# The products of values between two products of scores, and one copy on VectorE, in slots without maxima

### What is the reference?

```python
ada = silu(cond) @ w_ada + b_ada                 # shift, scale, gate, twice
h = ln(x) * (1 + scale_a) + shift_a
q, k, v = split_heads(h @ w_qkv + b_qkv)         # 16 heads of 9
attn = softmax(q @ k.T * 9 ** -0.5)              # 512 x 512 per head
x = x + gate_a * (merge_heads(attn @ v) @ w_proj + b_proj)
h = ln(x) * (1 + scale_f) + shift_f
# layer 0: top-2 gates over 4 experts, gelu(h @ w1 + b1) @ w2 + b2
# layer 1: gelu(h @ w_fc1 + b_fc1) @ w_fc2 + b_fc2
x = x + gate_f * mlp(h)
```

### What does the change do?

Two things are changed, both only in the slots without maxima, of which each layer has six. The products of values of the slot before are issued ahead of the fourth product of scores instead of behind it. The copy of the seventh group's output out of PSUM, in slot (7,1), is an instruction of VectorE at the end of that slot in its program, where it was one of ScalarE. The eighth group's copy was VectorE's already.

```diff
@@ VectorE @@
                 g, k = finishes(stage)
-                if k == 1 and kind == "tail":
+                if k == 1 and (kind == "tail" or unit_of(stage) is None):
 
                     gn = HG * stage[1] + g
                     dve.wait_ge(p_used, NT * (gn + 1))
@@ ScalarE @@
                 g, k = finishes(stage)
-                if k == 1 and kind == "slot":
+                if k == 1 and kind == "slot" and unit_of(stage) is not None:
                     gn = HG * stage[1] + g
                     act.wait_ge(p_used, NT * (gn + 1))
                     if gn >= 2:
@@ TensorE @@
                 u = unit_of(stage)
                 for k4 in range(NT):
+                    if kind == "slot" and k4 == NT - 1 and u is None:
+                        _, n0, g, k = stage
+                        second(n0, *((g, k - 1) if k else (g - 1, NT - 1)))
                     if u is not None:
                         n, p = stage[1] + u // NH, u % NH // 2
                         b = n % B
@@ TensorE @@
-                if kind == "slot" and (g or k):
+                if kind == "slot" and (g or k) and u is not None:
                     second(n0, *((g, k - 1) if k else (g - 1, NT - 1)))
```

### What does the profiler show before the change?

The page is one execution under the profiler, slowest core; times in us unless marked ns, Lnnn a source line. Parts: engine busy times, 40 slices in busy tenths (PEclk is TensorE's granted clock), DMA queues, the critical chain, the costliest instruction groups (busy, mean ns, idle before and its releaser), DMA issues.

```text
span 405.8 us, 6383 instructions
## 1 busy us (share of the span) xinstructions
PE 353.0 (87%) x2087; PEld 156.6 (39%) x2087; DVE 297.2 (73%) x845; ACT 217.8 (54%) x441; POOL 108.9 (27%) x202
## 2 busy tenths in 40 slices
PE   8799979888878888999999987839898888887996
PEld 5445322222222333685846625503132222322555
DVE  7971888999998755273498166796989998972733
ACT  2344127798878765406154230236778887786330
POOL 5409995886554000000000001111144221110000
PEclk9899998999999998999999999977999999999999
DMA  7034763256313000000001430000342000000001
GB/s 192 9 83 106 184 132 77 74 152 186 90 36 93 3 0 2 0 2 1 2 0 41 117 107 0 2 0 0 83 121 65 2 3 0 3 0 2 1 2 58
DMA packets 20491, 20.62 MB, mean 51 GB/s; under 512 B 6613, under 2 KB 17322, under 8 KB 20458
## 3 DMA queue, kind: packets, MB, share of 16 engines
q1 hardware_dynamic: 14366, 17.23, 15.8%
q0 software_dynamic: 4448, 2.14, 2.8%
q10 hardware_dynamic: 1644, 0.85, 0.7%
HBM read 15.84 MB, written 4.14 MB: 49 GB/s over the span
## 4 chain that ended last, share of the span: by engine, by line
PE 48%; DVE 40%; issue 5%; DMA 3%; ACT 2%; SPq 1%; DVEq 0%; ACTq 0%
DVE nmax L1058 22%; PE bank L1422 11%; PE bank L1406 8%; PE bank L1280 6%; PE bank L1450 4%; PE bank L1432 3%; PE bank L1487 2%; PE bank L1409 2%; DVE hN L750 2%; DVE hN L790 2%; PE bank L1469 2%; ACT prob L1230 1%; DMA Qs<-mT 1%; PE bank L1363 1%; PE bank L1329 1%
## 5 line engine op out<-in xcount | busy, mean ns | idle before, releaser
L1058 DVE TENSOR_REDUCE nmax<-bank 128x1 f32<-128x512 f32 x256 | 162.8, 681 | 29.8 <-PE bank L1450 29.1
L1230 ACT ACTIVATE prob<-bank 128x512 f32<-128x512 f32 x256 | 133.4, 602 | 37.2 <-PE bank L1469 30.0
L1450 PE MATMUL bank<-Ks,Qs 54*128 54x512 bf16 x256 | 83.3, 390 | 22.5 <-DVE nmax L1058 19.9
L1469 PE MATMUL bank<-Qs,Ks 56*128 56x512 bf16 x256 | 83.4, 391 | 10.4 <-ACT prob L1230 6.1
L658 POOL DMA_DIRECT2D Qs<-mT x32 | 17.6, 552 | 204.2 <-ACT mT L1237 204.2
L1280 PE MATMUL bank<-prob,Va 128*32 128x512 f32 x512 | 71.5, 634 | 0.1
L1211 ACT ACTIVATE big<-bank 128x512 f32<-128x512 f32 (+1 forms) x46 | 27.4, 597 | 58.8 <-PE bank L1409 58.8
L1450 PEld LDWEIGHTS bank<-Ks,Qs 54*128 54x128 bf16 x256 | 19.6, 94 | 94.0 <-DVE nmax L1058 75.3
L1422 PE MATMUL bank<-w,big 128*128 128x144 f32 (+1 forms) x320 | 43.8, 303 | 2.2 <-DVE nmax L1058 2.2
L1422 PEld LDWEIGHTS bank<-w,big 128*128 128x128 f32 (+1 forms) x320 | 37.5, 189 | 7.6 <-DVE nmax L1058 2.8
L1406 PE MATMUL bank<-hTb,w 128*128 128x512 f32 x72 | 37.0, 595 | 0.0
(11 more groups left out here) (178 smaller groups left out, 443.9 us busy)
## 6 DMA issues: line engine op xcount, KB each, us to landing
qk_parts<-prob SPq DMA_DIRECT2D x8, 192.0 KB
mod<-modulation SPq DMA_DIRECT2D x5, 288.0 KB, 4.3
Ks<-qk_parts SPq DMA_DIRECT2D x12, 108.0 KB
Qs<-qk_parts SPq DMA_DIRECT2D x24, 54.0 KB
Qs<-qk_parts SPq DMA_DIRECT2D x36, 36.0 KB
w<-in_L_cond_w_dram SPq DMA_DIRECT2D x3, 432.0 KB, 4.2
w<-in_L_cond_w_dram SPq DMA_DIRECT2D x4, 288.0 KB, 3.3
qk_parts<-staged SPq DMA_DIRECT2D x4, 192.0 KB
```

The source lines that it names most:

```text
L1058: V.tensor_reduce(nmax[:, half, q * NT + tile:q * NT + tile + 1], bank[:, :], AX.X, ALU.max, negate=True).then_inc(s_free, 1)
L1230: A.activation(probs[:, k % 2, j ^ 1, :], bank[:, :], ACT.Exp, scale=SCALE).then_inc(t_free, 1)
L1450: M.matmul(bank[:, :], Qs[b][rows, p, tile * P:(tile + 1) * P], Ks[b][rows, p, :], start=True, stop=True).then_inc(s_full, 1)
L1469: M.matmul(bank[:, :], Ks[b][rows, p, k * P:(k + 1) * P], Qs[b][rows, p, :], start=True, stop=True).then_inc(t_full, 1)
```

### How long did it take before?

| | |
|---|---|
| time, median of 3 runs | 408.16 us (407.77 to 408.87) |
| the profiled execution's own time | 407.91 us |
| its span | 405.8 us |
| TensorE matmul busy | 353.0 us (87%) |
| VectorE busy | 297.2 us (73%) |
| ScalarE busy | 217.8 us (54%) |
| L1280, products of values | x512, mean 634 ns, 71.5 us busy |
| L1469, products of scores | x256, mean 391 ns, 83.4 us busy |
| L1230, exponentials | x256, mean 602 ns, 133.4 us busy |
| chain that ended last | PE 48%, DVE 40%, issue 5%, DMA 3%, ACT 2% |

### What did the forecast say?

Slots without maxima were taken as bound by ScalarE's exponentials and VectorE's layer-norm chain for the first batch row. Twice 2.9 us per layer gave 5.8 us, so 413.9 us, 8 times in 10 between 412.2 and 416.0.

### What happened to the run time?

The edit cost 4.4% of the run time.

| | before | after |
|---|---|---|
| time, median | 408.51 us (4 runs) | 426.52 us (4 runs, 422.5 to 430.07) |
| ratio to before | | 1.0443 (95% interval 1.0392 to 1.0495) |
| profiled execution's own time, span | 407.91, 405.8 us | 430.07, 428.3 us |
| mean granted TensorE clock | 0.974 | 0.912 |

The kernel became 18 us slower.

The account below looks back on a forecast made before the run.

Parts of the forecast that it names:

- The copy holds back the norm: On VectorE after slot (7,1), the seventh group's copy waits for slot (6,3)'s products of values, starting the norm's statistics 3.3 us later.
- The size of this part: Per layer, the late norm shifts the transposes and slots (7,2) and (7,3), costing 2.8 to 3.0 us after 0.5 returns.
- The products of values of slot (6,3) were to start when that slot's exponentials end: In slot (6,3), start put at 358.92, less about 0.3 won before, 358.6; statistics then at about 360.5.
- 0.5 us was to come back by the new order: Behind the delayed turn, the products' new order was to return about 0.5 us of the shift per layer.
- The clock: Behind TensorE's longer idle time, a lower granted clock may add a microsecond.
- The gaps of 0.33 us: ScalarE idles before a slot's exponentials, three gaps per layer; moving products of values ahead of the fourth score product closes most.
- The 0.92 us ahead of slot (7,3): Wait before slot (7,3), of which the products' new order was to help 0.5 us.
- Nothing from ScalarE's freed copy: Removing ScalarE's own copy of the seventh group gains nothing, since ScalarE waits for the turn anyway.

### Why was the prediction right in its direction and wrong in its size?

Forecast were 413.9 us, in a range of 412.2 to 416.0; 426.5 us were measured. The main cause is the place of the seventh group's copy in VectorE's program, ahead of the layer norm: with the full change and only the norm run ahead of that copy, the time was 406.4 us, 0.999 of before. The cost of that place comes in two parts, of which the forecast had one: the norm is late (6 to 9 us), and TensorE, left idle meanwhile, then runs at half clock for about 20 us in each layer (9 to 12 us).

- **The copy holds back the norm: right, and shown.** Queued norm work does not advance in slots without maxima, so it stands behind the copy, which waits for the products of values of slot (6,3). The statistics start 3.64 us later (6.96 instead of 3.32 us after slot (6,2) begins in the second layer); 3.3 was forecast. With the copy moved alone the time was 1.042 of before. With the norm run ahead of the copy, which stayed on VectorE, it was 0.999. So the place costs and the engine does not. In the profile VectorE did nothing for 3.48 us ahead of the copy, and the statistics, with no idle time of their own ahead of them, began 0.61 us after the copy's start. The Trainium skill, "TensorE: Matmul & The Clock Gate", section "Architectural detail: the array is 16× 32×32, not 1× 128×128", calls VectorE a strict FIFO. The trace agrees: nothing passed the waiting copy.
- **The size of this part: right in kind, somewhat too small.** The forecast was 2.9 us per layer, 5.8 in all (408.16 and 5.8 add up to 414.0, where 413.9 was written). With 44 unused products per layer keeping TensorE busy during the wait, all else as in the change, 414.5 us were measured against 408.3 of before: 6.3 us by the medians, about 9 by the ratio of 1.0223 (1.0138 to 1.0308), and 7.5 by the two profiles from slot (6,2) of the first layer to the end, 3.8 of them in the second layer. Two steps of the sum were off. The products of values of slot (6,3) were to start when that slot's exponentials end; in the profile of the change these end at 371.32, and the products start at 371.83, behind a score product that waits for the same exponentials. And 0.5 us was to come back by the new order: with TensorE kept busy the transposes began 3.8 us later than before and the last copy 3.5 us later, so 0.2 us came back.
- **The clock: the term that failed.** The forecast was that a lower granted clock "may add a microsecond". It added 12.0 us by the medians, 426.5 less 414.5, the difference between the change with and without the idle time; 12.2 by the two profiles from slot (6,2) of the first layer to the end, and about 9 by the ratios. In the second layer alone it is 61.70 - 55.77 = 5.9 us from slot (6,2) to the end. The profile shows TensorE idle from 375.5 to 380.2 us, a clock of 0.51 in 378 to 380, 0.50 until 398 and 1.00 again from 400; products of values there take 1.93 us where they took 1.06. The two levels are 1.2 and 2.4 GHz. The delay had been counted as a shift of the work behind it at unchanged durations. The profile before had the warning: its clock was at 0.50 from 153 to 156 us, behind a wait of 1.2 us after a thin stretch, and products of values (16 matmuls) took 3.46 us there and 2.21 in the second layer. In the second layer the clock halved with the full change and with the copy moved alone, where TensorE stood idle for 4.6 and 4.9 us. It stayed at 1.00 from slot (6,2) to 400 us in the profiles of the four kernels without that idle time: before, the products moved alone, the norm first, and TensorE kept busy. The first layer is less clean, as every kernel has a drop there: 20 us at half clock with the full change, but also 3 before, 3 with TensorE kept busy, 7 with the norm first and 17 with the products moved alone. The same page of the Trainium skill, Part 1, says that half rate is the array's idle state and that activity releases it. The trace agrees on the first half of this, as the clock fell while TensorE had nothing to do; it came back only after some 18 us of work.
- **The gaps of 0.33 us: wrong.** They were to close when the products of values moved ahead of the fourth score product. With the products moved alone the time was 1.0035 of before (0.9976 to 1.0094), 0.5 us less in the second layer. The count left out that the third score product also waits for the previous slot's last exponential. That product, the products of values and the fourth score product take 1.7 us in a row, more than the three exponentials that hide them (1.57 us), so the gap moved to the fourth exponential (0.40 us). The 0.92 us ahead of slot (7,3) did shrink to 0.31, but 0.33 us opened within slot (7,2).
- **Nothing from ScalarE's freed copy: right.** With the norm first and the copy on VectorE the second layer's end took 51.69 us, with the copy on ScalarE 51.41.

How the two parts share the loss is known to a few us only: the full change was timed on another occasion than the four experiments, and runs of before alone spread from 403 to 418 us. Both parts come from the one misplaced instruction, since with the norm first the time is that of before and neither the delay nor the drop stands in the second layer.

### What carries over to other kernels?

An instruction moved to another engine brings its wait with it, and everything behind it in that engine's program waits too: look up what is still queued there before moving it, and put it behind work that is already ready. When a change leaves TensorE idle for some microseconds, price what follows at the lower clock as well; here that put 9 to 12 us on top of a loss of 6 to 9. A gap ahead of an engine closes only if the whole sequence that feeds it got shorter: reordering three products around the same wait moved it from the first exponential to the fourth.

### What did the runs show of the hardware that was not expected?

With 4.6 us without work TensorE fell to half clock and stayed there for 20 us in either layer, though it was busy for most of them (1.84 of 2 us at 380 to 382, 1.94 at 396 to 398). With the copy moved alone the idle time was longer, about 4.9 us, and the clock was back after some 10 us in the second layer, and after some 7 in the first, where it fell once more from 156 to 159. What decides this was not settled.

The clock can also fall without such a wait: with the products moved alone it was 0.63 in 144 to 146 us and 0.50 until 161, with no idle time of TensorE over 0.6 us in the four microseconds ahead of it, and the first layer's stretch took 23.25 us where it took 19.95 with the norm first. The mean granted clock also differs between executions of one program: the kernel before had 0.983 in its run of 402.99 us and 0.938 in its run of 417.62. So a difference of one microsecond needs many runs here.
